# Attention outputs turned by VectorE and moved by DMA into two landing places, instead of transposed on TensorE

### What is the reference?

```python
h = relu(layernorm(x))
q, k, v = (h @ W + b, split into 8 heads of 64, for W, b of Q, K, V)
scores = einsum('bihd,bjhd->bhij', q, k) / sqrt(64) + where(adj == 0, -1e9, 0)
x = x + einsum('bhij,bjhd->bihd', softmax(scores), v)      # heads side by side
h = relu(layernorm(x))
deg = adj.sum(axis=1)                                       # norm_adj = D^-1/2 adj D^-1/2
x = x + einsum('nm,bmo->bno', norm_adj, h @ weight) + bias
```

### Which lines change?

Each head's `o_bank` (128 x 512, both halves) is turned by one VectorE transpose in blocks of 32x32 into `stage`, and four DMAs move it to one of two places of `landed`. GpSimd then adds the two halves, multiplies by the inverted sums and adds to `acc`, in three operations of 128 x 256 per head. `o_lower_half` of ScalarE, `o_add`, `normalise_out` and `add_pair` of VectorE and `turn_out` of TensorE are gone. Four tables name the slot of each step for each head; head 4's move stands in slot 26, behind the K doubling of slot 25. Two more x transposes stand ahead of the adjacency products in `ORDER`. The slots of the second LayerNorm, of `add_bv`, of the loads of `acc` and of two x statistics shift, and two small LayerNorm operations go from VectorE to GpSimd.

```diff
@@ -41,19 +41,19 @@
-    ("K", 3, 0), ("Q", 3, 0), ("G", 0, -1), ("X", 0, 1), ("G", 1, -1), ("X", 1, 1), ("G", 2, -1), ("X", 2, 1),
-    ("X", 3, 1), ("G", 3, -1), ("K", 0, 1), ("Q", 0, 1), ("V", 0, 1), ("V", 1, 1), ("K", 1, 1), ("Q", 1, 1),
+    ("K", 3, 0), ("Q", 3, 0), ("X", 0, 1), ("X", 1, 1), ("G", 0, -1), ("X", 2, 1), ("G", 1, -1), ("X", 3, 1),
+    ("G", 2, -1), ("G", 3, -1), ("K", 0, 1), ("Q", 0, 1), ("V", 0, 1), ("V", 1, 1), ("K", 1, 1), ("Q", 1, 1),
 )
 PARTS = (3, 2, 3, 3, 2, 3, 2, 3) * 4
-X1_STATS = (5, 5, 6, 6)
-X1_RSTD = 7
-X1_APPLY = (8, 8, 10, 11)
-X1_HI = (9, 9, 11, 12)
-X1_LO = (10, 10, 12, 14)
-X_STATS = (26, 27, 28, 29)
+X1_STATS = (6, 6, 7, 7)
+X1_RSTD = 8
+X1_APPLY = (9, 9, 10, 11)
+X1_HI = (10, 10, 11, 12)
+X1_LO = (11, 12, 12, 14)
+X_STATS = (26, 27, 29, 30)
...
@@ -61,8 +61,8 @@
-ADD_BV = (15, 18, 20, 22)
-ACC_LOAD = (11, 11, 13, 14)
+ADD_BV = (18, 20, 22, 26)
+ACC_LOAD = (12, 13, 13, 15)
...
@@ -160,29 +160,15 @@
-def pair_after(n, later):
-    h = head_after(n, later)
-    return h // 2 if h is not None and h % 2 == 1 else None
-DIRECT = (3,)
-DIVIDED = PAIRS - len(DIRECT)
-def divided(p):
-    return p - sum(d < p for d in DIRECT)
-JOIN_LAG = (2, 2, 2, 2)
-def joined(b, n, first):
-    for p in range(PAIRS):
-        if pair_after(n, JOIN_LAG[p]) in (p, p - PAIRS):
-            return ours(b, pair_after(n, JOIN_LAG[p]), PAIRS, first)
+TURN_AT = (7, 11, 15, 21, 24, 28, 31, 35)
+MOVE_AT = (8, 12, 19, 22, 26, 28, 31, 35)
+MAKE_AT = (15, 16, 22, 24, 28, 30, 34, 37)
+ADD_AT = (18, 19, 23, 25, 29, 31, 34, 37)
+def heads_at(table, b, n, first):
+    return [(b - m // GB, h) for h, m in enumerate(table) if m % GB == n and not (first and m >= GB)]
...
@@ -246,7 +232,8 @@
-        osum = sb("osum", [P, 2, TB, P])
+        stage = sb("stage", [P, 4, TB, 32])
+        landed = sb("landed", [P, 2, 4, TB, 32])
...
@@ -370,6 +347,15 @@
+            def exchange_out(b, h):
+                sp.wait_ge(o_turned, HEADS * b + h + 1)
+                sp.sem_inc(sp_gate, 1)
+                need(sp, att_added, HEADS * b + h - 1)
+                for q in range(4):
+                    sp.dma_start(landed[:, h % 2, q].rearrange("p i r -> p (i r)"),
+                                 stage[32 * q:32 * q + 32].rearrange("c b i r -> c b (i r)")).then_inc(o_landed, 16)
...
@@ -487,10 +476,7 @@
-                    if h % 2 == 0:
-                        need(pe, o_done, HEADS * b + h - 1)
-                    else:
-                        pair_left(pe, b, h // 2 - 1)
+                    need(pe, o_turned, HEADS * b + h - 1)
...
@@ -507,13 +493,6 @@
-            def turn_out(b, p):
-                pe.wait_ge(o_done, HEADS * b + 2 * p + 2)
-                for i in range(TB):
-                    mm = nc.tensor.transpose(o_bank[1][:, P * i:P * i + P], osum[:, p % 2, i], ident[:])
-                mm.then_inc(o_turned, 1)
...
@@ -612,17 +587,6 @@
-            def o_lower_half(b, h):
-                act.wait_ge(pv_done, HALVES * b + 2 * (h + 1))
-                bb, p = (b, h // 2 - 2) if h > 3 else (b - 1, PAIRS - 2 + h // 2)
-                if p in DIRECT:
-                    need(act, o_turned, PAIRS * bb + p + 1)
-                else:
-                    need(act, att_added, DIVIDED * bb + divided(p) + 1)
-                rows = slice(HD * (h % 2), HD * (h % 2) + HD)
-                nc.scalar.copy(osum[rows, h // 2 % 2].rearrange("p i n -> p (i n)"), o_bank[h % 2][HD:P, :]).then_inc(o_lower, 1)
...
@@ -775,44 +733,16 @@
-            def o_add(b, h):
-                dve.wait_ge(o_lower, HEADS * b + h + 1)
-                rows = slice(HD * (h % 2), HD * (h % 2) + HD)
-                both = osum[rows, h // 2 % 2].rearrange("p i n -> p (i n)")
-                nc.vector.tensor_tensor(both, o_bank[h % 2][0:HD, :], both, ALU.add).then_inc(o_done, 1)
+            def turn_out(b, h):
+                dve.wait_ge(pv_done, HALVES * b + 2 * (h + 1))
+                nc.vector.sem_inc(dve_gate, 1)
+                need(dve, o_landed, 64 * (HEADS * b + h))
+                nc.vector.transpose(stage[:], o_bank[h % 2][:].rearrange("p (i c b) -> p b i c", i=TB, b=4)).then_inc(o_turned, 1)
             def invert_sums(b, p):
                 dve.wait_ge(exp_done, 2 * TB * (PAIRS * b + p + 1))
                 nc.vector.reciprocal(sums[:, 2 * p:2 * p + 2], sums[:, 2 * p:2 * p + 2]).then_inc(rsums_done, 1)
-            def normalise_out(b, p):
-                dve.wait_ge(rsums_done, PAIRS * b + p + 1)
-                dve.wait_ge(o_turned, PAIRS * b + p + 1)
-                nc.vector.tensor_tensor(
-                    osum[:, p % 2].rearrange("p i (h d) -> p i h d", d=HD),
-                    o_bank[1][:].rearrange("p (i h d) -> p i h d", i=TB, d=HD),
-                    sums[:, 2 * p:2 * p + 2].rearrange("p h i -> p i h").unsqueeze(3).to_broadcast([P, TB, 2, HD]),
-                    ALU.mult).then_inc(att_done, 1)
-            def add_pair(b, p):
-                dve.wait_ge(rsums_done, PAIRS * b + p + 1)
-                dve.wait_ge(o_turned, PAIRS * b + p + 1)
-                dve.wait_ge(acc_biased, PAIRS * b + p + 1)
-                for i in range(TB):
-                    for e in range(2):
-                        cols = slice(P * p + HD * e, P * p + HD * e + HD)
-                        last = nc.vector.scalar_tensor_tensor(
-                            acc[:, i, cols], o_bank[1][:, P * i + HD * e:P * i + HD * e + HD],
-                            sums[:, 2 * p + e, i:i + 1], acc[:, i, cols], ALU.mult, ALU.add)
-                last.then_inc(pair_added, 1)
-            def join(b, p):
-                invert_sums(b, p)
-                if p in DIRECT:
-                    add_pair(b, p)
-                else:
-                    normalise_out(b, p)
...
@@ -823,12 +753,6 @@
-                dve.wait_ge(moments_done[n], TB * (b + 1))
-                nc.vector.scalar_tensor_tensor(ln[n]["var"][:], ln[n]["mv"][:, :, 1], EPS, ln[n]["mv"][:, :, 1],
-                                               ALU.add, ALU.max).then_inc(var_done[n], 1)
-                nc.vector.scalar_tensor_tensor(ln[n]["mv"][:, :, 0], ln[n]["mv"][:, :, 0], -2.0, ln[n]["mv"][:, :, 0],
-                                               ALU.mult, ALU.add).then_inc(nmean_done[n], 1)
...
@@ -948,6 +867,10 @@
+                pool.wait_ge(moments_done[n], TB * (b + 1))
+                nc.gpsimd.sem_inc(pool_gate, 1)
+                nc.gpsimd.tensor_scalar(ln[n]["mv"][:, :, 0], ln[n]["mv"][:, :, 0], -1.0, None, ALU.mult).then_inc(nmean_done[n], 1)
+                nc.gpsimd.tensor_scalar(ln[n]["var"][:], ln[n]["mv"][:, :, 1], EPS, None, ALU.add).then_inc(var_done[n], 1)
...
@@ -977,17 +900,26 @@
-            def add_attention(b, p):
-                pool.wait_ge(att_done, DIVIDED * b + divided(p) + 1)
-                pool.wait_ge(acc_biased, PAIRS * b + p + 1)
-                cols = slice(P * p, P * p + P)
-                nc.gpsimd.tensor_tensor(acc[:, :, cols], acc[:, :, cols], osum[:, p % 2], ALU.add).then_inc(att_added, 1)
+            def make_attention(b, h):
+                pool.wait_ge(o_landed, 64 * (HEADS * b + h + 1))
+                mine = landed[:, h % 2, 0:2]
+                nc.gpsimd.tensor_tensor(mine, mine, landed[:, h % 2, 2:4], ALU.add).then_inc(o_summed, 1)
+                pool.wait_ge(rsums_done, PAIRS * b + h // 2 + 1)
+                pool.wait_ge(o_summed, HEADS * b + h + 1)
+                nc.gpsimd.tensor_tensor(mine, mine, sums[:, h].unsqueeze(1).unsqueeze(3).to_broadcast([P, 2, TB, 32]),
+                                        ALU.mult).then_inc(att_made, 1)
+            def add_attention(b, h):
+                pool.wait_ge(att_made, HEADS * b + h + 1)
+                pool.wait_ge(acc_biased, PAIRS * b + h // 2 + 1)
+                to = acc[:, :, HD * h:HD * h + HD].rearrange("p i (q r) -> p q i r", q=2)
+                nc.gpsimd.tensor_tensor(to, to, landed[:, h % 2, 0:2], ALU.add).then_inc(att_added, 1)
             def add_bias(b, t):
                 if t == 0:
-                    pool.wait_ge(att_added, DIVIDED * (b + 1))
-                    pool.wait_ge(pair_added, len(DIRECT) * (b + 1))
+                    pool.wait_ge(att_added, HEADS * (b + 1))
...
```

More of the change, by code:

```diff
@@ L281, in gnn_layers @@
         done = {k: sem(f"{k}_done") for k in "XAKQVGL"}
-        dve_gate = sem("dve_gate")
+        dve_gate, pool_gate = sem("dve_gate"), sem("pool_gate")
         stats_done = [sem(f"stats_done{n}") for n in range(2)]
@@ L298, in gnn_layers @@
         exchanged = [sem(f"exchanged{s}") for s in range(4)]
-        o_lower, o_done = sem("o_lower"), sem("o_done")
-        o_turned, rsums_done, att_done, att_added, pair_added = (
-            sem(n) for n in ("o_turned", "rsums_done", "att_done", "att_added", "pair_added"))
+        o_turned, o_landed, o_summed, rsums_done, att_made, att_added = (
+            sem(n) for n in ("o_turned", "o_landed", "o_summed", "rsums_done", "att_made", "att_added"))
```

(45 more changed lines are left out.)

### Where does the old version spend its time?

The page is one execution under the profiler, slowest core; times in us unless marked ns, Lnnn a source line. Parts: engine busy times, 40 slices in busy tenths (PEclk is TensorE's granted clock), DMA queues, the critical chain, the costliest instruction groups (busy, mean ns, idle before and its releaser), DMA issues.

```text
span 2944.6 us, 58953 instructions
## 1 busy us (share of the span) xinstructions
PE 2879.7 (98%) x16400; PEld 2500.3 (85%) x16400; DVE 2547.6 (87%) x5489; ACT 2226.7 (76%) x4116; POOL 1914.6 (65%) x1131
## 2 busy tenths in 40 slices
PE   6899999999999999999999999999999999999997
PEld 5788888888888888888888888888888888888885
DVE  6888888888888888888888888888888888888884
ACT  5878777877777877777777777777777777777873
POOL 2667666667666676666676666676666666566763
PEclk9999999999999999999999999999999999999998
DMA  5656555665655665656666556656566656566562
GB/s 154 167 141 164 148 149 146 157 158 146 163 143 149 159 162 142 159 144 150 153 163 150 149 146 155 157 146 163 143 152 153 163 142 155 147 155 153 146 152 68
DMA packets 374716, 442.68 MB, mean 150 GB/s; under 512 B 44176, under 2 KB 306320, under 8 KB 374672
## 3 DMA queue, kind: packets, MB, share of 16 engines
q1 hardware_dynamic: 374672, 442.15, 60.0%
HBM read 72.88 MB, written 33.55 MB: 36 GB/s over the span
## 4 chain that ended last, share of the span: by engine, by line
PE 91%; DVE 3%; DMA 2%; SPq 2%; issue 1%; ACT 1%; POOL 1%; DVEq 0%; POOLq 0%; ACTq 0%
PE group_bank L424 56%; PE score_bank L480 15%; PE o_bank L504 15%; PE o_bank L514 2%; PE group_bank L468 2%; DMA KS<-KS 1%; SPq L369 1%; DVE blocks L775 1%; DVE score_bank L765 0%; SPq L360 0%; POOL PTLO L1003 0%; DVE KS L742 0%; DVE stats L818 0%; DVE hT L750 0%; ACT hn L630 0%
## 5 line engine op out<-in xcount | busy, mean ns | idle before, releaser
L1003 POOL TENSOR_TENSOR PTLO<-PTLO,PTHI 128x1024 fp32r<-128x1024 f32 x512 | 1232.1, 2406 | 736.6 <-ACT PTHI L612 736.1
L605 ACT ACTIVATE score_bank<-score_bank,nmin 128x512 f32<-128x512 f32 x1024 | 678.4, 663 | 413.7 <-DVE nmin L765 401.9
L765 DVE CUSTOM_DVE_ANT_0 score_bank<-score_bank,mask 128x512 f32<-128x512 f32 x1024 | 711.3, 695 | 243.5 <-PE score_bank L480 230.9
L775 DVE STREAM_TRANSPOSE blocks<-score_bank 128x512 f32<-128x512 f32 x1024 | 728.3, 711 | 62.4 <-ACT score_bank L605 58.3
L480 PE MATMUL score_bank<-KS,QS 128*128 128x512 f32 x2048 | 654.7, 401 | 24.6 <-DVE blocks L775 10.2
L504 PE MATMUL o_bank<-PTHI,VS 128*128 128x256 f32 x2048 | 540.0, 286 | 8.3 <-POOL PTLO L1003 8.2
L612 ACT CAST PTHI<-PTLO 128x1024 fp32r<-128x1024 f32 x512 | 537.3, 1049 | 14.1 <-DMA PTLO<-blocks 7.1
L504 PE MATMUL o_bank<-PTLO,VS 128*128 128x256 f32 x2048 | 531.3, 281 | 0.0
L504 PEld LDWEIGHTS o_bank<-PTHI,VS 128*128 128x128 f32 x2048 | 387.7, 189 | 43.4 <-POOL PTLO L1003 5.9
L504 PEld LDWEIGHTS o_bank<-PTLO,VS 128*128 128x128 f32 x2048 | 386.6, 189 | 31.7
L424 PE MATMUL group_bank<-AT,H 128*128 128x512 f32 x1524 | 400.2, 398 | 9.7 <-DVE H L941 9.4
(11 more groups left out here) (78 smaller groups left out, 3438.5 us busy)
## 6 DMA issues: line engine op xcount, KB each, us to landing
PTLO<-blocks SPq DMA_DIRECT2D x2048, 128.0 KB, 2.7
KS<-KS SPq DMA_DIRECT2D x256, 256.0 KB, 4.1
hn<-in_x_dram SPq DMA_DIRECT2D x128, 256.0 KB, 3.8
acc<-in_x_dram SPq DMA_DIRECT2D x128, 256.0 KB, 2.9
out_dram<-res SPq DMA_DIRECT2D x128, 256.0 KB, 2.6
blocks<-in_L_gnn_Wk_dram SPq DMA_DIRECT2D x1, 1024.0 KB, 8.2
res<-in_L_gnn_Wq_dram SPq DMA_DIRECT2D x1, 1024.0 KB, 10.4
acc<-in_adj_dram SPq DMA_DIRECT2D x1, 1024.0 KB, 12.6
```

What stands on the lines that cost most here:

```text
L605: nc.scalar.activation(scores[:], scores[:], ACT.Exp, scale=-1.0, bias=nmin[:, h, i:i + 1], accum_out=sums[:, h, i:i + 1]).then_inc(exp_do ...
L765: nc.vector.tensor_tensor_reduce(scores[:], scores[:], mask[:, i], 1.0, 3.4e38, ALU.add, ALU.min, nmin[:, h, i:i + 1]).then_inc(masked, 1)
L775: nc.vector.transpose(to[:, :, :, i % 2], score_bank[score_place(m)][:].rearrange("p (j c b) -> p b j c", j=TB, b=4)).then_inc(turned, 1)
L1003: nc.gpsimd.tensor_tensor(PTLO[:, k % 4], PTLO[:, k % 4].bitcast(F32), PTHI[:, k % 2].rearrange("p m q r -> p q m r").bitcast(F32), ALU.su ...
```

### How long did it take before?

| what | before |
|---|---|
| median of 3 runs | 2947.12 us |
| the profiled execution's own time | 2946.38 us |
| span of the profile | 2944.6 us |
| busy: TensorE / VectorE / ScalarE / GpSimd | 98% / 87% / 76% / 65% |
| DMA queue, share of 16 engines | 60.0% |
| bytes moved | 442.68 MB |
| PE group_bank, score_bank and o_bank products in the chain that ended last (L424, L480, L504) | 56%, 15%, 15% |
| PE o_bank L514 in that chain | 2% |

### Did it help?

The edit cost 1.9% of the run time.

The changed kernel takes 3003.59 us, the median of 4 runs (2996.63 to 3008.53), beside 2946.89 us for the kernel before: a ratio of 1.0193, with a 95% interval of 1.0181 to 1.0205. It is slower by about 57 us. The profiled execution is the fastest of the four: 2996.63 us, with a span of 2994.8 us. The span of the kernel before was 2944.6 us, so the two profiles lie 50 us apart.

A forecast was written before the change was run, and what follows sets the result against it. The prediction took TensorE to bound the kernel: 2947 less 53 us for the transposes, plus 3 for a longer end, plus 8 for late GpSimd subtractions, less 4 of old waits, gives 2901 us, range 2889 to 2936.

The forecast's parts named there:

- TensorE bounds the kernel, and its transposes are worth 53 us: TensorE, busy 98% of the span: removing 512 attention-output transposes, 1.8% of 2944.6 us, was to save 53 us.
- VectorE's load falls: VectorE: eight additions of 672 ns per batch become eight transposes priced at 711 ns; divisions and small adds go.
- GpSimd rises to about 2290 us and has room: GpSimd: 15.6 us of new operations against 3.9 per batch, raising 1914.6 us to about 2290, 79% of the new span.
- the late subtractions: GpSimd's subtractions coming late: by judgement 0.25 us a batch, 8 us more in all.
- The moves add 67 MB, and the exchanges have slots to spare: DMA: 67 MB added to 442 MB; exchanges land in 2.7 us, with three slots of about 2.9 us before use.
- The earlier x transposes may take away 4 us of old waits: TensorE's order: x transposes placed earlier were to remove some 4 us of old waits.
- The way to a slower kernel that the prediction named: GpSimd and DMA queue: late heads delay subtractions, TensorE waits 0.3 us for each of 256 heads; 2971 us, slower 0.12.

### Why was the prediction wrong?

The prediction was 2901 us, faster, with 0.12 for slower; measured were 3003.59 us, slower by 57 us. The main cause of the outcome is two stalls of TensorE in each batch that the schedule of the change brings, together worth more than the transposes it saves. The DMA issues of the moves make the doubling of K late, that is the two DMAs that copy the K of a pair of heads between the two halves of the partitions and without which the pair's scores cannot start. Scores are left waiting (issuing four x loads two slots earlier, with nothing else changed, took 56 us off, to 2947.72 us). And the new order of x transposes and adjacency products asks for a bank that VectorE is still emptying (in the kernel before, the order alone cost 46 us, to 2992.01 us).

Step by step:

- *TensorE bounds the kernel, and its transposes are worth 53 us.* This held: 512 matmuls went, and in the middle of the run the chain of before was TensorE alone. The 53 us were not measured by themselves, but a gain of that size is there. The changed kernel with early x loads took 2947.72 us and the kernel before with the new order 2992.01 us; both have the bank stall, and the first is 44 us faster although it waits some 16 us more for GpSimd and at the end. With the order put back and head 3's move left out, the kernel took 2921.89 us, 24 us under the kernel before.
- *VectorE's load falls.* It did, from 2547.6 to 2414.0 us busy.
- *GpSimd rises to about 2290 us and has room.* It rose to 2337.6 us; the late subtractions, which write `PTLO`, cost TensorE 11 to 19 us more than before, where the prediction put 8. This was not the cause: with GpSimd's work unchanged (2335.0 us) and only head 3's move left out the kernel took 2942.55 us.
- *The moves add 67 MB, and the exchanges have slots to spare.* This is the step that failed most, as the issue time of the moves was put at nothing. It looked at bytes and at landing times, and those did hold: exchanges land in 2.7 us as before, and with half of the moves' bytes the kernel still took 3000.66 us. What it left out is the time of the issuing queue. An issue of a move takes 0.60 us, four take 2.5 us, and with eight heads that is 20 us more a batch in one queue that works in order. The profile of the kernel before had the price: the four issues of an exchange took 2.56 us there. The queue's waits for exchange data fell from 1000.4 to 295.0 us. The exchanges had slack, but the K doubling behind them had hardly any: it was issued 1.2 to 1.8 us after K was ready before, and 3.4 to 4.2 us after it in the changed kernel. TensorE then waited 31 times, 47 us in all, where 7 waits and 8.5 us stood before, and after three of the waits its granted clock fell to 0.50 for some 3.4 us, which cost about 5 us more.
- *The earlier x transposes may take away 4 us of old waits.* The sign was wrong. They cost 1.5 us a batch, since with them the first adjacency product takes over the bank of the last Q product (31 waits, 36.0 us on TensorE and 48.6 us on its weight loads). The rotation of three banks and the lengths of the groups, one piece against four, could be read from the kernel's tables.
- *The way to a slower kernel that the prediction named: a late head holds up the subtraction queued behind it on GpSimd, 2971 us.* The direction came out so, but by another path. The queue that counted was that of the DMAs, and what it held up was the K doubling, not the subtractions.

The sum of the trace then reads, from the profiled spans: 50 us more, to be made of 53 us less for the transposes, 36 to 49 us more for the bank that VectorE's operation on Q is emptying, 39 to 42 us for the doubled K, 11 to 19 us for the subtractions into `PTLO`, 5 us for the clock, and 6 us for the end (the first product of the last batch's second layer waits 15.5 instead of 9.4 us). That gives 44 to 68 us; the lower ends are TensorE's own waits, the upper ones those of its weight loads. The stalls depend on each other: putting back only the order gave 14.6 us (2989.01 us) and not 45, because TensorE, in the profiled execution, waited 57.0 us for the doubled K instead of 47.1, waited 14.8 us for VectorE's H rows, and spent nine stretches at the lower clock instead of three.

The Trainium skill, on the page "DMA: Bandwidth & Descriptors", section "Issuing engines are not separate DMA queues", says that the time a sequencer takes to initiate a DMA is usually small relative to the DMA itself. In this trace the issue is not small: 0.60 us stand against 2.1 us from issue to landing for a move of 64 KB, and the issues do not overlap in the queue, while the DMAs do.

### What carries over to other kernels?

Price a DMA in two places: its bytes in the DMA engines, and its issue in the queue of the engine that sends it. The second adds up without overlap, and the one to look at is the DMA with the least slack in that queue, even if the change does not touch it. The queue's own waits tell how much idle time it has left, and the timeline shows what stands ahead of the tight DMA; moving work out from in front of it can be worth more than making it smaller.

When groups rotate through banks, reordering long and short groups changes who inherits whose bank; write down for each group which engine must have emptied the bank, and how long ago. A stall that is removed can widen another one, so test causes alone and together.

### What did the runs show of the hardware?

The issue time of a DMA from SyncE did not follow its bytes: a move of 64 KB in runs of 512 bytes and one of 32 KB in runs of 256 bytes both took 603 ns (median), an exchange of 128 KB 2.48 us for four, and a load of 256 KB of x only about 0.48 us (1.91 us for four). Halving the bytes of 1024 moves lowered the DMA share from 68.1% to 64.0%, and the landing of a move from 2.1 to 1.9 us.

A wait of TensorE of some 2 us could cost more than its own length: after 3 of the 31 waits on the doubled K in the changed kernel (1.93 to 2.61 us long), and after 9 in the one with the order put back (1.82 to 3.44 us), the granted clock stood at 0.50 for some 3.4 us, once for twice as long. A stretch of 3.4 us cost about 1.7 us of TensorE's work. Why only some of the waits did this stays open.
